# V copies split between SyncE and GpSimd, and three buffer slots exchanged, in a two-layer convolution on eight cores

### What is the reference?

```python
# x: (32, 512, 48, 48) float32; _gn: group norm, 32 groups of 16 channels
def _L0_conv_ref(x, Wc, bc, Wkk, bkk, Wck, bck, b_ad, Wf, bf):
    f = relu(einsum('oc,nchw->nohw', Wc, x) + bc)               # 512 -> 128
    gk1 = relu(mean(x, axis=(2, 3)) @ Wc.T + bc)
    g_kern = (gk1[:, :, None] * Wkk + bkk).reshape(N, Cm, 3, 3)
    xm = x.reshape(N, C, 3, 16, 3, 16).max(axis=(3, 5))
    sk = relu(einsum('oc,nckl->nokl', Wc, xm) + bc)
    gs = stack([g_kern, sk], axis=2)
    dynW = relu(einsum('oj,ncjkl->nockl', Wck, gs) + bck)        # a 3x3 kernel per image
    y = vmap(conv_one)(f, dynW) + b_ad                           # 128 -> 128
    return einsum('oc,nchw->nohw', Wf, y) + bf                   # 128 -> 512

x = x + _L0_conv_ref(_gn(x), ...)
x = x + _L1_conv_ref(_gn(x), kernels, 32)                        # grouped 3x3, 16 -> 16 in 32 groups
```

### What was edited?

GpSimd now issues the four V copies of planes 2 and 3 of every chunk, after its own low halves, on a semaphore `v_pool` of its own; SyncE keeps planes 0 and 1. The slots of `big` are given by two tables: x 1 of images 2 and 3 has moved into the slots of output 0 of the images before, output 3 of images 0 to 2 into those that x 1 has left, and so on. The copy of output 3 then waits for the low halves of chunk 1 and not for a store, and the load of x 1 waits for the store of output 0. The order of the loads, of moments and maxima on VectorE, of one store, and of two ScalarE steps goes with it.

```diff
 F_SIZE = HL_SIZE // 2
 HALF_ROWS = HW // 2
 HALF_PLANE = HALF_ROWS * HW
+X_HOME = [[0, 1, 2, 3], [4, 5, 6, 7], [0, 8, 2, 3], [4, 9, 6, 7]]
+T_HOME = [[8, 9, 10, 1], [9, 10, 1, 5], [10, 1, 5, 8], [0, 10, 2, 3]]
 XS_RING = 5
 CUNITS = Q * NT
...
         first_half_in = [sem(f"first_half_in{odd}") for odd in range(2)]
         x_in = [[sem(f"x_in{odd}{c}") for c in range(Q)] for odd in range(2)]
         t_in = [sem(f"t_in{c}") for c in range(Q)]
-        v_in = [[sem(f"v_in{c}{g}") for g in range(2)] for c in range(Q)]
+        v_in = [sem(f"v_in{c}") for c in range(Q)]
+        v_pool = [sem(f"v_pool{c}") for c in range(Q)]
         stored = [sem(f"stored{c}") for c in range(Q)]
         pool_const, group_const, vec_const, dve_const = sem("pool_const"), sem("group_const"), sem("vec_const"), sem("dve_const")
         first_prep, first_stat, first_mm, first_sd = sem("first_prep"), sem("first_stat"), sem("first_mm"), sem("first_sd")
...
         def x_at(n, c):
-            return big[:, 4 * (n % 2) + c, :]
+            return big[:, X_HOME[n][c], :]
         def t_at(n, c):
-            return big[:, c if n == N - 1 else 8 + (Q * n + c) % T_SLOTS, :]
+            return big[:, T_HOME[n][c], :]
         def x_tile(n, c, t):
...
             if value > 0:
                 eng.wait_ge(semaphore, value)
+        def v_free(eng, n, c):
+            if n == N - 1 and c == 0:
+                eng.wait_ge(b_mm, N * NT)
+            elif n == N - 1 and c == 1:
+                eng.wait_ge(c_mm, N * CUNITS)
+            elif n == N - 1:
+                eng.wait_ge(d_mm, (n - 1) * PAIRS + (c + 1) * PER_CHUNK)
+            else:
+                reached(eng, d_mm, n * PAIRS + (c - 2 + 1) * PER_CHUNK)
+                if n == 0 and c == 0:
+                    eng.wait_ge(act_moments, 4)
+                if n == 0 and c == 1:
+                    eng.wait_ge(f_lo, NT)
+        def v_plane(eng, n, c, h, cr):
+            lo = GUARD + cr * 2 * WINDOW - PITCH * (cr % 2) - cr // 2
+            return eng.dma_start(v_at(n, c)[64 * h + cr:64 * h + 64:4, :, :, :].rearrange("p j s m -> p j (s m)"),
+                                 hl_at(n, c)[h::2, lo:lo + 2 * WINDOW])
         block = ctx.enter_context(nc.Block())
...
                 middle = BANDS * STRETCH
                 if c < Q - 1:
-                    if n >= 2:
+                    if n >= 2 and c == 1:
+                        sp.wait_ge(stored[0], (n - 1) * 16)
+                    elif n >= 2:
                         sp.wait_ge(hl_lo, 2 * ((n - 2) * Q + c + 1))
                     sp.dma_start(x_at(n, c), x[n, c]).then_inc(x_in[n % 2][c], 16)
                 else:
...
                         sp.wait_ge(rows_done, 1)
                     else:
                         sp.wait_ge(k_lo, K_PARTS)
+                elif m == 0 and n == N - 1 and c == 1:
+                    sp.wait_ge(stored[0], n * 16)
                 elif m == 0 and n == N - 1:
                     sp.wait_ge(hl_lo, 2 * ((n - 1) * Q + c + 1))
+                elif m == 0 and c == Q - 1:
+                    sp.wait_ge(hl_lo, 2 * (n * Q + 1 + 1))
                 elif m == 0:
-                    before = Q * n + c - T_SLOTS
-                    sp.wait_ge(stored[before % Q], (before // Q + 1) * 16)
+                    sp.wait_ge(stored[c + 1], n * 16)
                 for q in range(4):
                     lo = q * PLANE + m * HALF_PLANE
                     sp.dma_start(t_at(n, c)[64 * m + q:64 * m + 64:4, :].rearrange("p (j m) -> p j m", j=GQ),
                                  x_at(n, c)[:, lo:lo + HALF_PLANE]).then_inc(t_in[c], 16)
-            def copy_v(n, c, g):
-                sp.wait_ge(hl_lo, 2 * (n * Q + c) + g + 1)
-                if g == 0:
-                    if n == N - 1 and c == 0:
-                        sp.wait_ge(b_mm, N * NT)
-                    elif n == N - 1 and c == 1:
-                        sp.wait_ge(c_mm, N * CUNITS)
-                    elif n == N - 1:
-                        sp.wait_ge(d_mm, (n - 1) * PAIRS + (c + 1) * PER_CHUNK)
-                    else:
-                        reached(sp, d_mm, n * PAIRS + (c - 2 + 1) * PER_CHUNK)
-                        if n == 0 and c == 0:
-                            sp.wait_ge(act_moments, 4)
-                        if n == 0 and c == 1:
-                            sp.wait_ge(f_lo, NT)
+            def copy_v(n, c):
+                sp.wait_ge(hl_lo, 2 * (n * Q + c) + 1)
+                v_free(sp, n, c)
                 for h in range(2):
-                    for cr in (2 * g, 2 * g + 1):
-                        lo = GUARD + cr * 2 * WINDOW - PITCH * (cr % 2) - cr // 2
-                        sp.dma_start(v_at(n, c)[64 * h + cr:64 * h + 64:4, :, :, :].rearrange("p j s m -> p j (s m)"),
-                                     hl_at(n, c)[h::2, lo:lo + 2 * WINDOW]).then_inc(v_in[c][g], 16)
+                    for cr in (0, 1):
+                        v_plane(sp, n, c, h, cr).then_inc(v_in[c], 16)
             def store(n, c):
...
                 copy_t(n - 1, 1, 1)
                 if n >= 2:
                     store(n - 2, 3)
-                copy_v(n - 1, 0, 0)
-                copy_v(n - 1, 0, 1)
+                copy_v(n - 1, 0)
                 if more:
                     load_x(n + 1, 0)
                 copy_t(n - 1, 2, 0)
                 copy_t(n - 1, 2, 1)
-                copy_v(n - 1, 1, 0)
-                copy_v(n - 1, 1, 1)
-                if more:
-                    load_x(n + 1, 1)
-                    load_x(n + 1, 2)
-                copy_v(n - 1, 2, 0)
-                store(n - 1, 0)
-                copy_v(n - 1, 2, 1)
+                copy_v(n - 1, 1)
                 copy_t(n - 1, 3, 0)
                 copy_t(n - 1, 3, 1)
-                if more:
+                store(n - 1, 0)
+                copy_v(n - 1, 2)
+                if more:
+                    load_x(n + 1, 2)
+                if more:
+                    load_x(n + 1, 1)
                     load_x(n + 1, 3)
                     sp.wait_ge(x_in[(n + 1) % 2][3], ((n + 1) // 2 + 1) * 16)
                     store(n - 1, 1)
-                    copy_v(n - 1, 3, 0)
-                    copy_v(n - 1, 3, 1)
+                    copy_v(n - 1, 3)
                     copy_t(n, 0, 0)
                     store(n - 1, 2)
                 else:
-                    for c in range(Q - 1):
-                        copy_t(n, c, 0)
+                    copy_t(n, 0, 0)
+                    copy_t(n, 1, 0)
+                    copy_t(n, 2, 0)
                     store(n - 1, 1)
-                    copy_v(n - 1, 3, 0)
-                    copy_v(n - 1, 3, 1)
+                    copy_v(n - 1, 3)
                     copy_t(n, 3, 0)
             def last():
                 n = N - 1
                 for c in range(Q - 1):
                     copy_t(n, c, 1)
-                copy_v(n, 0, 0)
-                copy_v(n, 0, 1)
-                copy_v(n, 1, 0)
-                copy_v(n, 1, 1)
-                copy_v(n, 2, 0)
-                copy_v(n, 2, 1)
-                copy_v(n, 3, 0)
-                copy_v(n, 3, 1)
+                copy_v(n, 0)
+                copy_v(n, 1)
+                copy_v(n, 2)
+                copy_v(n, 3)
                 store(n - 1, 2)
                 store(n - 1, 3)
                 for c in range(Q - 1):
...
                 pool.tensor_tensor(hl_data(n, c, g, 1), x_planes(n, c, g).rearrange("p (q a w) -> p q a w", q=2, w=HW),
                                    hl_data(n, c, g, 0), ALU.subtract).then_inc(hl_lo, 1)
+            def copy_v(n, c):
+                pool.wait_ge(hl_lo, 2 * (n * Q + c) + 2)
+                v_free(pool, n, c)
+                for h in range(2):
+                    for cr in (2, 3):
+                        v_plane(pool, n, c, h, cr).then_inc(v_pool[c], 16)
             def first_f_low(t):
                 pool.wait_ge(f_hi, t + 1)
...
                 x_low(n, range(XS_RING, 12))
                 low_half(n - 1, 0, 0)
                 low_half(n - 1, 0, 1)
+                copy_v(n - 1, 0)
                 x_low(n, range(12, 16))
                 low_half(n - 1, 1, 0)
                 low_half(n - 1, 1, 1)
+                copy_v(n - 1, 1)
                 x_low(n, range(16, 20))
                 low_half(n - 1, 2, 0)
                 low_half(n - 1, 2, 1)
+                copy_v(n - 1, 2)
                 low_half(n - 1, 3, 0)
                 low_half(n - 1, 3, 1)
+                copy_v(n - 1, 3)
                 if n + 1 < N:
                     x_low(n + 1, range(XS_RING))
...
                 step(n)
             pool.wait_ge(b_mm, N * NT)
             pool.memset(fl_half[:, :], 0.0).then_inc(fl_zero, 1)
+            for c in range(Q):
+                copy_v(N - 1, c)
...
                     before, images = ((0, 0), (3, n), (0, n + 1), (1, n + 1))[c]
                 else:
                     before, images = ((3, n), (0, n + 1), (1, n + 1), (2, n + 1))[c]
```

(58 more changed lines are left out.)

### Where does the old version spend its time?

How to read it: one execution, slowest core, us unless ns; L and a number is a source line. 1 busy time by engine, 2 the same in 40 slices (tenths; PEclk the granted TensorE clock), 3 DMA queues, 4 the chain that set the end, 5 groups by cost and what they waited for, 6 DMA issues and landing times.

```text
span 412.2 us, 10247 instructions; the slowest of 8 cores (404.3 to 412.2 us)
## 1 busy us (share of the span) xinstructions
PE 364.9 (89%) x4223; PEld 299.8 (73%) x4223; DVE 261.2 (63%) x591; ACT 223.9 (54%) x344; POOL 148.7 (36%) x102
## 2 busy tenths in 40 slices
PE   0799999978899998799999999899999999857955
PEld 0754788866688876678878888688788887747845
DVE  5786899774248784778157688977235244666632
ACT  3444797477936506366936606666937327398000
POOL 1015249025964104516675106425866024100000
PEclk9999999999999998899999999899999999997997
DMA  7999000224498762795598782894792949999996
GB/s 214 299 332 330 41 1 2 57 58 116 124 237 235 221 228 82 232 269 145 199 264 247 202 269 71 263 264 125 234 216 81 271 112 290 213 204 224 257 363 257
DMA packets 35024, 80.87 MB, mean 196 GB/s; under 512 B 4929, under 2 KB 21314, under 8 KB 31394
## 3 DMA queue, kind: packets, MB, share of 16 engines
q1 hardware_dynamic: 34402, 79.63, 67.0%
q10 hardware_dynamic: 576, 0.59, 0.7%
HBM read 21.94 MB, written 18.87 MB: 99 GB/s over the span
## 4 chain that ended last, share of the span: by engine, by line
PE 37%; DMA 10%; ACT 8%; SPq 7%; issue 6%; DVE 5%; POOL 2%; ACTq 0%
PE pcd L1384 16%; PE pab L1266 5%; PE pab L1267 5%; PE pab L1268 5%; ACT big L521 4%; SPq L342 4%; SPq L319 3%; DMA big<-big 3%; DMA out<-big 2%; POOL hl L464 2%; DMA big<-x 2%; ACT hl L534 2%; DMA vv<-hl 2%; PE pcd L1266 2%; PE pcd L1267 2%
## 5 line engine op out<-in xcount | busy, mean ns | idle before, releaser
L1384 PE MATMUL pcd<-vv,k_h 64*64 64x288 f16 x1792 | 91.0, 294 | 6.6 <-issue 3.7
L481 POOL TENSOR_TENSOR xs<-big,xs 128x480 fp32r<-128x480 f32 (+1 forms) x60 | 70.4, 1195 | 64.2 <-ACT xs L552 64.2
L464 POOL TENSOR_TENSOR hl<-big,hl 128x1152 f16<-128x1152 f32 x24 | 55.4, 2314 | 90.8 <-ACT hl L534 90.2
L1065 DVE SCALAR_TENSOR_TENSOR big<-pcd,kout,big 128x576 f32<-128x576 f32 x64 | 51.9, 812 | 41.6 <-PE pcd L1384 41.4
L1266 PE MATMUL pab<-fh,dynh 128*128 128x480 f32 (+1 forms) x180 | 71.3, 396 | 3.3 <-DVE fl L1036 3.0
L1384 PE MATMUL pcd<-vv,k_l 64*64 64x288 f16 x896 | 71.5, 293 | 2.0 <-issue 2.0
L1268 PE MATMUL pab<-fh,dynl 128*128 128x480 f32 (+1 forms) x180 | 69.5, 386 | 0.0
L1267 PE MATMUL pab<-fl,dynh 128*128 128x480 f32 (+1 forms) x180 | 69.3, 385 | 0.0
L521 ACT ACTIVATE big<-big,b_t,s_t 128x1152 f32<-128x1152 f32 x32 | 42.8, 1337 | 48.1 <-DMA big<-big 41.3
L1384 PEld LDWEIGHTS pcd<-vv,k_h 64*64 64x64 f16 x1792 | 54.9, 108 | 18.0 <-issue 11.3
L1053 DVE SCALAR_TENSOR_TENSOR big<-pcd,cols,big 128x480 f32<-128x480 f32 (+1 forms) x80 | 51.6, 696 | 13.0 <-PE pcd L1268 12.9
(11 more groups left out here) (158 smaller groups left out, 522.1 us busy)
## 6 DMA issues: line engine op xcount, KB each, us to landing
big<-big SPq DMA_DIRECT2D x124, 144.0 KB, 3.4
out<-big SPq DMA_DIRECT2D x15, 1152.0 KB, 6.0
vv<-hl SPq DMA_DIRECT2D x104, 156.5 KB, 4.2
big<-x SPq DMA_DIRECT2D x12, 1152.0 KB, 9.6
big<-x SPq DMA_DIRECT2D x8, 576.0 KB, 10.3
big<-kw SPq DMA_DIRECT2D x1, 2048.0 KB, 30.5
fh_half<-fl_half SPq DMA_DIRECT2D x8, 156.5 KB, 3.1
xs_half<-hl SPq DMA_DIRECT2D x8, 156.5 KB, 3.7
```

The costliest lines, as they stand in the source:

```text
L464: pool.tensor_tensor(hl_data(n, c, g, 1), x_planes(n, c, g).rearrange("p (q a w) -> p q a w", q=2, w=HW), hl_data(n, c, g, 0), ALU.subtrac ...
L481: pool.tensor_tensor(xs_natural(1, n, i), by_plane(x_tile(n, c, t)), f32(xs_natural(0, n, i)), ALU.subtract).then_inc(xs_lo, 1)
L1065: vec.scalar_tensor_tensor(out=dst, in0=acc, scalar=kout[:, 2:3], in1=dst, op0=ALU.mult, op1=ALU.add).then_inc(out_done, 1)
L1384: ins = pe.matmul(acc, w_[64 * h:64 * h + 64, p, tap, :], v[64 * h:64 * h + 64, j, low, rows, kc:kc + HW], start=tap == 0 and term == 0, s ...
```

### How long did it take before?

| what | value |
|---|---|
| timed runs | 417.69, 423.34, 435.65 us (median 423.34) |
| the profiled execution | 413.96 us, span of its slowest core 412.2 us |
| spans of the eight cores | 404.3 to 412.2 us |
| busy share of the span | PE 89%, PEld 73%, DVE 63%, ACT 54%, POOL 36% |
| V copies (`vv<-hl`) | 104 issues of 156.5 KB, median 4.2 us from issue to landing |
| copies into output slots (`big<-big`) | 124 issues of 144 KB, median 3.4 us |
| stores (`out<-big`) | 15 issues of 1152 KB, median 6.0 us |
| TensorE's waits, longest first | first x 12.5 us; "issue" 6.3; first V copy of the last image 5.8; means of the next image 4.4 (2 times) |

### Faster or slower?

Run time went up by 3.2%.

| | before | changed |
|---|---|---|
| timed runs, median | 420.51 us | 430.12 us |
| ratio of the times, 95% interval | 1 | 1.0322 (1.027 to 1.0375) |
| spans of the eight cores, profiled execution | 404.3 to 412.2 us | 419.6 to 428.3 us |
| TensorE's waits between 100 us and the last c tile, mean of the eight cores: for V of chunk 0 | 0.6 us | 7.3 us |
| the same: for the means of the next image | 4.1 us | none |

The change made the kernel 3.2% slower, 13.5 us of 420.51; the forecast was 417 us, between 408 and 429. The ratio compares undisturbed runs alone, while the medians are of all six (two of the changed kernel, 437.81 and 456.03 us, ran at a lower clock on some of the cores), so the difference of the medians, 9.6 us, is not the effect.

What follows compares the result with a forecast made beforehand. TensorE was taken to bound the steady part, idle only near a step's end, waiting for the next image's means. 5 us gained less 1 us lost took 4 us off about 421: 417 us, between 408 and 429 in 8 of 10 cases.

Steps and rivals of the forecast that it cites:

- splitting the V copies costs about 1 us, at the last image: Last image: GpSimd's four V copies begin after the second low half; TensorE starts within 1 us of 373.55, rather later.
- The price of an issue: Starting one V copy: 0.69 us each on SyncE, 5.54 us for eight; half of these issues saved there.
- The strongest way to slower: GpSimd's 16 DMAs an image at 1.5 us or more delay low halves; TensorE waits some 4 us in three steps: 428 us.
- the exchange takes the store out of the chain: End of a step: a 9.88 us store no longer delays output 3's copy; x 3 comes some 5 to 9 us earlier.
- half of 9.4 us: TensorE's waits for the next image's means: 5.6 us idle plus at most 3.8 us low clock; about half, 5 us, gained.
- The sum: Whole kernel: 5 us gained and 1 us lost, 4 us less than about 421 us, giving 417 us.

### Why was the prediction wrong?

The main cause of the 3.2% is the split of the V copies (`hl` into `vv`) between two engines: the four of chunk 0 which GpSimd issues lost their place ahead of the load of x 0. The exchanged slots and the orders that go with them are the smaller cause. In the kernel before, SyncE issued all eight copies and then the 1152 KB load in one queue, and the copies landed in 3.0 us. In the changed kernel SyncE goes on to the load after its own four; GpSimd's four were issued 0.2 to 2.6 us behind it, their queue moved nothing between 112 and 117 us while the load ran, and they landed after 10.4 us in step 1 and 7.6 us in step 2. TensorE waited 5.20 and 3.73 us for them (slowest core; 7.3 us in the mean of the cores) and then took 5.98 and 5.73 us over pairs that take 3.19 us, at a granted clock of 0.50, 1.2 GHz. With the load held back until they had landed, the same four copies from GpSimd took 2.8 us. With chunk 0 given back to SyncE the wait was 0.3 us and the ratio 1.016; with only chunk 0 left to GpSimd the wait was 6.7 us and the ratio 1.029; with the split undone altogether and the slots kept exchanged, 0.4 us and 1.0095.

Point by point:

- *That splitting the V copies costs about 1 us, at the last image.* This is the step that failed most. The last image came out as forecast: from its first normalisation to the first matmul on V it took 13.3 us in the mean of the cores against 13.1 before (14.27 against 12.24 on the slowest core of each kernel, but the cores of either kernel differ by as much). The price of an issue was right too: 0.51 us on GpSimd, 0.69 before on SyncE. The middle steps were put at nothing, and there the loss was: the forecast left out what stands in SyncE's order behind the first half of the copies. SyncE's queue before showed it: eight copies from 105.83 us, the x load at 110.80. In the last step, in which no x is loaded, the split cost TensorE no wait in front of the first pair: GpSimd's copies landed in 4.5 us.
- *The strongest way to slower, that a DMA takes GpSimd 1.5 us and delays its low halves, so that TensorE waits some 4 us a step.* The time that it gave, 428 us, and the waits are near, and that is luck, as the mechanism is another: an issue took 0.51 us, GpSimd was busy 42% of the span against 36% before, and a hold on the x load alone, with GpSimd's program unchanged, brought the landing to 2.8 us.
- *That the exchange takes the store out of the chain, brings x 3 some 5 to 9 us earlier and so frees TensorE from its wait for the means.* This was right: in step 1 the second half of the load of x 3 was issued at 154.7 us in the mean of the cores instead of 162.2, the wait was 4.1 us and is gone, and the window in which it lay runs at full clock.
- *That half of 9.4 us, 5 us, is gained by it.* This failed. The exchange alone, without the split, made the kernel 1% slower, although the load of x 3 was then issued another 9 us earlier, at 146.1. The prediction named the maxima that move behind, into a VectorE busy 4.5 to 4.8 of 5 us, and allowed for them by a round half instead of a time. They measured 3.44 us a step, just in front of the centred sums (the cell maxima less the mean, of which the next image's kernel is made); TensorE waited 3.2 us for these in each of two steps, on every core, 6.4 us where it had waited 4.1 for the means, and came back at a clock of 0.72. With these reductions left out that wait went and the ratio fell from 1.0095 to 0.9821. So at the end of a step VectorE's work stood right behind the chain that was shortened.
- *The sum.* 4 us faster was forecast, 13.5 us slower was measured: about 9 us are the split's (1.0322 against 1.0095, with the exchange in place) and 4 us the exchange's.

The Trainium skill, page "DMA: Bandwidth & Descriptors", section "Issuing engines are not separate DMA queues", says that DMAs started by SyncE, ScalarE or GpSimd run on the same 16 engines and interleave, and that starting them from several engines saves only the time of starting them. The trace agrees on the saving: SyncE's issues for a chunk fell from 4.92 to 2.44 us, and the landing got no better. The section "SWDGE vs HWDGE vs iDMA" of that page of the Trainium skill says that a DMA engine takes turns between its queues. The trace shows both queues moving data between 117 and 121 us, but none of GpSimd's for 5 us before that, while 99 packets of the load went by; whatever turns were taken here, they were not short ones.

What stays open: whether the split of chunks 1 to 3 costs some tenths of a per cent, why the copies had no turn while the load ran, and what the exchange would gain if the maxima were moved elsewhere instead of left out.

### To carry to other kernels

A queue is also an order: before a group of DMAs is divided between two issuing engines, look at what the first engine issues next, since a large load that stood behind the whole group is then ahead of half of it. When a wait is taken out of a chain, sum up what else the waiting engine needs before its next piece of work; here VectorE's work moved to just in front of it, and the idle time came back longer than before, 6.4 us in place of 4.1. Count the clock too: the waits of 5.20 and 3.73 us cost TensorE another 2.8 and 2.5 us, as the two pairs behind them ran at 1.2 GHz. And compare a wait over all cores before reading a cost from it: the slowest cores alone showed 2 us at the last image where the mean shows 0.2.

### What did the runs show of the hardware?

- Two queues of DMAs did not share evenly at this grain: GpSimd's queue moved nothing for 5 us beside a 1152 KB load, then 0.64 MB in the 4 us after it. For one of the microseconds ahead of that neither queue moved anything.
- GpSimd issued a DMA of 156.5 KB in 0.5 to 0.6 us, and with the load held back it landed in 2.8 us, as from SyncE.
- After 5.20 us without a matmul TensorE was at 1.2 GHz for the next two pairs, 5.98 us instead of 3.19.
